# Moving the transposes of the next rows ahead of one quad's scores in TensorE's order

## The chip, the cores and the metric

The kernel runs on the 8 cores of one Trainium2 chip. Each core computes one of 8 batch items alone; no core waits for another. The metric is device time in microseconds (us) of the slowest core. The median of three runs before the change is 550.62 us (550.2 to 551.29).

Five engines of a core work side by side, each with its own instruction stream in a fixed order: TensorE (PE, matrix products; its weight loads are listed as PEld), VectorE (DVE), ScalarE (ACT), GpSimd (POOL) and SyncE (SP, which starts the DMAs). Semaphores hold an instruction back until another engine has delivered.

## The reference

The input is `x` (8, 256, 256) and a context of the same shape. Every product is float32.

```
x = x + cross_attention(layernorm(x), ctx)            # 16 heads of 16
x = x + stack(layernorm(x)):                          # 6 layers
        x = attn(shift_tokens(x)) + x                 # 16 heads of 64, window 64
        x = ffn(shift_tokens(x)) + x                  # layernorm, W1, a * gelu(gate), W2
x = x + cross_attention(layernorm(x), ctx)
x = x + silu-gated ffn(layernorm(x)), hidden 768

attn:  q, k, v = x @ Wqkv;  q, k = l2norm(q), l2norm(k), then rotary
       sim = q k^T * 8 inside a window, masked;  softmax;  out = probs @ v;  out @ Wo
```

The change touches the stack alone.

## The kernel before

The stack is `stack_phase`. The 256 rows of a batch item are two tiles of 128 rows. A layer of one tile is a *half*, numbered `s` from 0 to 11 (`HALVES` = 12; even `s` is tile 0 of layer s/2, odd `s` tile 1). The work of a half is cut into named steps. Each engine has a list of steps (`PE_ORDER` at L61, `DVE_ORDER`, `ACT_ORDER`, `POOL_ORDER`, `SP_ORDER`), and `half_steps` (L86) unrolls it: the list is gone through once for each n, and an entry `name.index.lag` does the step for half s = n - lag. One pass of the list for one n is called a half-step here. Halves are so overlapped: while one ends its feed-forward (lag 2), the next is in its attention (lag 1), and the one after that begins (lag 0).

The steps on PE that matter here, with the lines at which their matrix products are recorded:

- `w2.0` (L387): the second feed-forward product, 128 rows deep. Its result is added to the running rows `y` by DVE (`add_ffn`, L546), which raises `y_ready`.
- `turn.i` (L298): four 128x128 transposes of the probabilities of quad i (4 heads) into `ps_pt`. ACT copies them to `probsT` (L644).
- `scores.i` (L281 for even s, L287 for odd s): q k^T of quad i into the two banks `ps_sim0` and `ps_sim1`. Its weights fill 64 of the array's 128 rows (`64*128` in the trace), for odd s 64 rows and 64 columns (`64*64`). It waits for `tr_moved` and for `sim_masked`, since there is one pair of `ps_sim` banks for all quads: DVE has to have read the quad before (`mask`, L466, which also takes the maxima).
- `weigh.i` (L314 for even s, L316 and L317 for odd s): probabilities times values. Its weights fill all rows and 64 columns (`128*64`). It waits for `pt_moved`, the ACT copy of `turn.i`.
- `xt.0` (L349): two 128x128 transposes of the rows `y` of the half that begins. It waits for `y_ready` of the half two before, which is the same tile one layer before (L347). ACT copies the result (`turned_rows`, L595), DVE takes the remainder (`low_rows_turned`, L420), and `qk.0` (L265 to L267) needs both.

Products that stand between them (`qk`, `v`, `tr`, `xnt`, `hidden`, `w2`, `wo`) use the full 128 x 128 array (`128*128`).

In a half-step the row stretch around the change is `w2.0` of half n-2, `turn.0` and `scores.2` of n-1, `xt.0` of n, `weigh.0`, `turn.1`, `scores.3` of n-1, `qk.0` of n. DVE's list has at this place `w2.0`, `invert.1`, `mask.2`, `xt.0`, a weight's low part, `mask.3`. ACT's has `move.0`, `xt.0`, `outputs.0`, `exp.2`.

Of the kernel before, what the change touches and what calls it, by code (L numbers as in the profile page):

```python
# [48 lines left out]
def chain(text):  # L49

    work = []
    for word in text.split():
        name, idx, lag = word.split(".")
        work.append((name, int(idx), int(lag)))
    return work
# [4 lines left out]

PE_ORDER = chain("""wo.0.2 qk.1.1 weigh.1.2 turn.2.2 qk.2.1 weigh.2.2 turn.3.2 wo.1.2 tr.0.1 weigh.3.2 wo.2.2 wo.3.2 qk.3.1  # L61
    tr.1.1 v.0.1 scores.0.1 tr.2.1 v.1.1 xnt.0.2 scores.1.1 hidden.0.2 hidden.1.2 hidden.2.2 tr.3.1 w2.0.2
    turn.0.1 scores.2.1 xt.0.0 weigh.0.1 turn.1.1 scores.3.1 qk.0.0""")
DVE_ORDER = chain("""low.5.1 qk.2.1 norm_keys.0.1 wo.0.2 qk.3.1 row_stats.0.2 mask.0.1 norm_rows.0.2 xnt.0.2 mask.1.1
    invert.0.1 norm_keys.1.1 up.0.2 up.1.2 w2.0.2 invert.1.1 mask.2.1 xt.0.0 low.2.0 mask.3.1 low.3.0
    low.0.-1 invert.2.1 qk.0.0 invert.3.1 qk.1.0 low.1.-1 low.4.0""")
# [1619 lines left out]
```

## Time and profile before

| | |
|---|---|
| median of 3 runs | 550.62 us (550.2 to 551.29) |
| profiled execution, own time | 551.42 us |
| its span on the slowest core (7) | 549.6 us |
| spans of the 8 cores | 540.3 to 549.6 us |
| PE busy | 505.4 us, 92% |
| DVE, ACT, POOL busy | 356.4, 358.9, 310.7 us |

The profile is of one execution on its slowest core. A row of the timeline gives the start and the length of a merged run of like instructions, and in brackets how long the engine was idle before it and what ended that. Matrix products overlap in PE's pipeline, so the distance from one start to the next is what a step costs, and not its length. Scores of even halves are recorded at L281, of odd halves at L287; both forms are shown below.

### The profile page before, as it was taken

What the parts mean: (1) busy time and instruction counts of PE and PEld (TensorE: products, weight loads), DVE (VectorE), ACT (ScalarE), POOL (GpSimd) and SP (SyncE); (2) the same over time, 40 slices, a digit from 0 to 9 for tenths busy, and PEclk for the clock granted to TensorE, in tenths of its full rate; (3) what the DMA queues carried; (4) which work ended last, traced back from release to release, by engine and by line L of the source; (5) the groups of instructions that cost most, each with busy time, mean ns of one, the idle gap of its engine ahead of it and who ended that gap; (6) DMA issues with size and microseconds to landing.
All of it is one profiled execution on the core that took longest, in us unless ns stands there. A gap on an engine that the chain in (4) does not pass through costs nothing. (4 is left out here: it accounts for less than half of the span.)

```text
span 549.6 us, 11101 instructions; the slowest of 8 cores (540.3 to 549.6 us)
## 1 busy us (share of the span) xinstructions
PE 505.4 (92%) x3735; PEld 379.0 (69%) x3735; DVE 356.4 (65%) x1099; ACT 358.9 (65%) x961; POOL 310.7 (57%) x353
## 2 busy tenths in 40 slices
PE   6997898999999999999999999999999988789787
PEld 2665465777876877777787777777777766565466
DVE  2676664759768585867868596777858632375533
ACT  3397037688686878688686878778686861177512
POOL 1087385876747686676747867473757621226500
PEclk8999999999999999999999999999999998999899
DMA  8700090112451023512432024511333000500000
GB/s 221 237 1 2 16 329 20 45 38 79 158 197 59 9 81 149 210 45 78 159 136 93 28 78 159 212 44 49 110 135 120 2 2 6 210 1 2 0 2 21
DMA packets 13761, 48.68 MB, mean 89 GB/s; under 512 B 1940, under 2 KB 5384, under 8 KB 12168
## 3 DMA queue, kind: packets, MB, share of 16 engines
q1 hardware_dynamic: 13704, 47.96, 25.8%
q8 instruction: 31, 0.51, 0.4%
q14 instruction: 26, 0.21, 0.1%
HBM read 46.91 MB, written 0.26 MB: 86 GB/s over the span
## 5 line engine op out<-in xcount | busy, mean ns | idle before, releaser
L635 ACT ACTIVATE probs<-probs,nbias,rn 128x128 f32<-128x128 f32 x192 | 92.6, 486 | 7.6 <-DVE nbias L472 7.4
L725 POOL TENSOR_TENSOR probs<-probs,rinv 128x512 f32<-128x512 f32 x48 | 50.3, 1047 | 77.9 <-DVE rinv L478 77.9
L720 POOL TENSOR_TENSOR rn<-ssc,minus_half 128x8 f32<-128x8 f32 x48 | 85.5, 1781 | 4.0
L378 PE MATMUL ps_mm<-xnT,w 128*128 128x128 f32 (+1 forms) x528 | 63.3, 281 | 4.2 <-DVE xnT L509 4.2
L265 PE MATMUL ps_mm<-wh,xth 128*128 128x512 f32 x144 | 67.0, 465 | 0.0
L710 POOL TENSOR_TENSOR qk_tok<-qk_tok,rot_tmp 128x512 f32<-128x512 f32 x48 | 61.3, 1278 | 9.1 <-DVE rot_tmp L441 9.1
L378 PEld LDWEIGHTS ps_mm<-xnT,w 128*128 128x128 f32 (+1 forms) x528 | 61.4, 194 | 6.5 <-issue 6.5
L603 ACT ACTIVATE squares<-ps_mm 128x512 f32<-128x512 f32 x48 | 28.7, 597 | 51.5 <-PE ps_mm L267 51.5
L267 PE MATMUL ps_mm<-wh,xtl 128*128 128x512 f32 x144 | 57.0, 396 | 0.0
L266 PE MATMUL ps_mm<-wl,xth 128*128 128x512 f32 x144 | 56.9, 395 | 0.0
L466 DVE CUSTOM_DVE_ANT_0 probs<-ps_sim,mask 128x128 f32<-128x128 f32 x192 | 44.2, 286 | 17.4 <-PE ps_sim L281 13.6
L433 DVE TENSOR_TENSOR qk_tok<-ps_mm,rope 128x512 f32<-128x512 f32 x48 | 32.7, 681 | 25.0 <-issue 14.8
L329 PE MATMUL ps_wo<-wo,oT 128*128 128x256 f32 x192 | 48.7, 386 | 0.0
L540 DVE TENSOR_TENSOR wl<-raw,wh 128x1024 fp32r<-128x1024 f32 x33 | 47.5, 1452 | 0.0
L329 PEld LDWEIGHTS ps_wo<-wo,oT 128*128 128x128 f32 x192 | 34.4, 190 | 5.7 <-issue 1.2
L387 PE MATMUL ps_mm<-w,hid 128*128 128x256 f32 (+1 forms) x144 | 37.8, 396 | 0.2 <-DVE hid L518 0.2
L635 ACT ACTIVATION_READ_ACCUMULATOR probs<-probs,nbias,rn 128x1 f32 x192 | 36.4, 190 | 0.0
L441 DVE TENSOR_TENSOR rot_tmp<-ps_mm,rope 128x256 f32<-128x256 f32 x96 | 35.7, 412 | 0.0
L455 DVE TENSOR_TENSOR qk_tok<-qk_tok,rn 128x512 f32<-128x512 f32 x24 | 22.3, 930 | 19.8 <-POOL rn L720 19.6
L644 ACT COPY probsT<-ps_pt 128x512 f32<-128x512 f32 x48 | 28.4, 591 | 9.7 <-PE ps_pt L298 9.7
L588 ACT CAST wh<-raw 128x1024 fp32r<-128x1024 f32 x33 | 34.6, 1049 | 0.0
L448 DVE TENSOR_REDUCE ss<-squares 128x8 f32<-128x512 f32 x48 | 32.3, 673 | 0.0
(247 smaller groups left out, 1156.4 us busy)
## 6 DMA issues: line engine op xcount, KB each, us to landing
raw<-in_stack_w SPq DMA_DIRECT2D x30, 512.0 KB, 4.4
w<-in_stack_w SPq DMA_DIRECT2D x6, 1408.0 KB, 8.8
wo<-in_stack_w SPq DMA_DIRECT2D x6, 1024.0 KB, 5.1
w<-in_stack_w SPq DMA_DIRECT2D x6, 768.0 KB, 4.8
first_raw<-in_stack_w SPq DMA_DIRECT2D x6, 512.0 KB, 11.9
ffn_ints<-in_ffn_w SPq DMA_DIRECT2D x3, 768.0 KB, 7.0
raw<-in_c_w SPq DMA_DIRECT2D x3, 512.0 KB, 5.7
a_raw_w<-in_a_w SPq DMA_DIRECT2D x1, 768.0 KB, 7.4
```

What stands on the lines that cost most here:

```text
L265: pe.matmul(out[:], xth[:, k, tokens], wh[:, at, cols], start=k == 0, stop=False)
L266: pe.matmul(out[:], xth[:, k, tokens], wl[:, at, cols], start=False, stop=False)
L267: mm = pe.matmul(out[:], xtl[:, k, tokens], wh[:, at, cols], start=False, stop=k == KD - 1)
L329: mm = pe.matmul(ps_wo[:, 0:DIM], oT[:, s % 2, p, :], wo[:, layer(s) % 2, p, :], start=p == 0, stop=p == PAIRS - 1)
L378: mm = pe.matmul(out[0:width, j * P:(j + 1) * P], w1[:, k, f, 0:width], xnT[:, k, :], start=k == 0, stop=k == KD - 1)
L387: mm = pe.matmul(out[:, 0:DIM], hid[0:rows, f, :], w2[0:rows, f, :], start=i == 0, stop=i == FT - 1)
L466: mm = ve.tensor_tensor_reduce(out=probs[:, qd, c, :], in0=ps_sim[h][:, j, :], in1=mask[:, tile(s), :], scale=1.0, scalar=-1.0e30, op0=ALU ...
L540: ve.tensor_tensor(wl[:, at, :], raw[:, n % RAW_SLOTS, :], wh[:, at, :].bitcast(F32), ALU.subtract).then_inc(w_ready, 1)
L635: mm = sc.activation(probs[:, qd, c, :], probs[:, qd, c, :], ACT.Exp, bias=nbias[:, qd, c:c + 1], scale=rn[:, s % 2, 0, 4 * qd + c:4 * qd ...
L710: gp.tensor_tensor(qk_tok[:, idx, :], qk_tok[:, idx, :], rot_tmp[:, i % 2, :], ALU.add).then_inc(qk_rotated, 1)
L720: gp.tensor_tensor(rn[:, s % 2, which, heads], ssc[:, s % 2, which, heads], minus_half[:], ALU.pow).then_inc(rn_ready[which], 1)
L725: gp.tensor_tensor(probs[:, qd], probs[:, qd], rinv[:, qd, :].unsqueeze(2).broadcast_to([P, 4, P]), ALU.mult).then_inc(normed, 1)
```

## The change

In `PE_ORDER` the entry `xt.0.0` moves from behind `scores.2.1` to ahead of it. The lists of the other engines are as they were.

```diff
 PE_ORDER = chain("""...
-    turn.0.1 scores.2.1 xt.0.0 weigh.0.1 turn.1.1 scores.3.1 qk.0.0""")
+    turn.0.1 xt.0.0 scores.2.1 weigh.0.1 turn.1.1 scores.3.1 qk.0.0""")
```

On PE, in the half-step in which the scores are of an odd half (`y` are the running rows, `ps_pt` the turned probabilities, `ps_sim` the scores, `ps_o` the weighed values), this stands in a row before:

```order
L387 MATMUL ps_mm<-w,hid 128x256 x6
L298 MATMUL ps_pt<-ident,probs 128x128 x4
L287 MATMUL ps_sim<-kT,qT 64x128 x8
L349 MATMUL ps_mm<-ident,y 128x128 x2
L316 MATMUL ps_o<-probsT,v 64x64
L317 MATMUL ps_o<-probsT,v 64x64
```

and this after:

```order
L387 MATMUL ps_mm<-w,hid 128x256 x6
L298 MATMUL ps_pt<-ident,probs 128x128 x4
L349 MATMUL ps_mm<-ident,y 128x128 x2
L287 MATMUL ps_sim<-kT,qT 64x128 x8
L316 MATMUL ps_o<-probsT,v 64x64
L317 MATMUL ps_o<-probsT,v 64x64
```

The two transposes of `y` now stand directly behind the four transposes of the probabilities, which follow the product whose result goes into `y`; the scores stand directly ahead of the weighing.

On PE, in the half-step in which the scores are of an even half, the same as a difference:

```order
 L387 MATMUL ps_mm<-w,hid 128x256 x6
 L298 MATMUL ps_pt<-ident,probs 128x128 x4
-L281 MATMUL ps_sim<-kT,qT 128x128 x4
 L349 MATMUL ps_mm<-ident,y 128x128 x2
+L281 MATMUL ps_sim<-kT,qT 128x128 x4
 L314 MATMUL ps_o<-probsT,v 64x128 x4
 L298 MATMUL ps_pt<-ident,probs 128x128 x4
```

There are 11 such places (n = 1 to 11). DVE, ACT, POOL and SP keep all their rows and their order, and the number of instructions is the same.

## Rows read from the trace of the kernel before

**Rows 1.** Busy time by engine in the stack's steady stretch; then clock, DMA

```profile
106.00:468.00 362.00, 345.11 (x2733) 272.78 (x2732) 250.80 (x868) 269.81 (x704) 230.20 (x248) 1.00 0.27 93
```

**Rows 2.** PE's longest wait in sum: total us, times, longest us

```profile
PE ps_mm L370 <- DVE xn L499: 6.8, 11, 1.3
```

**Rows 3.** Timeline of PE, scores of an odd half: start us, us, what

```profile
249.92 0.60 PE L298 MATMUL ps_pt<-ident,probs 128*128 128x128 f32 x4
250.45 0.67 PE L287 MATMUL ps_sim<-kT,qT 64*64 64x128 f32 x16
251.05 0.44 PE L349 MATMUL ps_mm<-ident,y 128*128 128x128 f32 x2
251.41 0.34 PE L316 MATMUL ps_o<-probsT,v 128*64 128x64 f32 x4
...
252.66 0.67 PE L287 MATMUL ps_sim<-kT,qT 64*64 64x128 f32 x16
253.26 0.50 PE L265 MATMUL ps_mm<-wh,xth 128*128 128x512 f32 x1
```

**Rows 4.** Timeline of PE, scores of an even half

```profile
281.85 0.60 PE L298 MATMUL ps_pt<-ident,probs 128*128 128x128 f32 x4
282.38 0.72 PE L281 MATMUL ps_sim<-kT,qT 64*128 64x128 f32 x8
283.03 0.44 PE L349 MATMUL ps_mm<-ident,y 128*128 128x128 f32 x2
283.40 0.66 PE L314 MATMUL ps_o<-probsT,v 128*64 128x128 f32 x8
```

**Rows 5.** Timeline of PE's weight loads, the odd half of Rows 3

```profile
251.04 0.20 PEld L349 LDWEIGHTS ps_mm<-ident,y 128*128 128x128 f32 x2 [0.17 <-issue]
```

**Rows 6.** Timeline of PE: four transposes between full-array products

```profile
246.50 0.60 PE L363 MATMUL ps_mm<-ident,qk_tok 128*128 128x128 f32 x4
246.93 3.15 PE L387 MATMUL ps_mm<-w,hid 128*128 128x256 f32 x12
```

**Rows 7.** Timeline of PE, first attention: 64-row product, then full, then 32-column

```profile
33.68 0.50 PE L1042 MATMUL a_ps_sim<-a_stacked 64*128 64x256 f32 x2
34.11 1.25 PE L1053 MATMUL a_ps_pt<-ident,a_probs 128*128 128x128 f32 x8
...
44.11 0.50 PE L1042 MATMUL a_ps_sim<-a_stacked 64*128 64x256 f32 x2
44.54 1.07 PE L1066 MATMUL a_ps_o<-a_turned,a_v 128*32 128x256 f32 x16
```

**Rows 8.** Timeline of DVE, the odd half of Rows 3

```profile
250.12 0.42 DVE L546 TENSOR_TENSOR y<-ps_mm,y 128x256 f32<-128x256 f32 x1 [2.23 <-PE ps_mm L387]
...
252.11 0.08 DVE L466 DVE_READ_ACCUMULATOR2_ANT mx<- 128x1 f32 x1
...
252.31 0.48 DVE L420 TENSOR_TENSOR xtl<-ps_mm,xth 128x128 fp32r<-128x128 f32 x2
```

**Rows 9.** DVE's adds to y: count, ns shortest/median/longest, first and last start

```profile
L546 DVE TENSOR_TENSOR y<-ps_mm,y x12: 423/424/426, 123.5 to 468.8; 128x256 f32<-128x256 f32 x12
```

**Rows 10.** Timeline of DVE: the end of the row norm

```profile
239.71 0.34 DVE L499 TENSOR_SCALAR xn<-shifted,mv,rstd 128x128 f32<-128x128 f32 x1
```

**Rows 11.** Timeline of PE: what waits for it, and scores behind it

```profile
240.19 0.41 PE L370 MATMUL ps_mm<-ident,xn 128*128 128x128 f32 x2 [0.96 <-DVE xn L499]
240.53 0.67 PE L287 MATMUL ps_sim<-kT,qT 64*64 64x128 f32 x16
```

**Rows 12.** Timeline of ACT: copies of turned probabilities, n = 6 and n = 12

```profile
250.55 0.59 ACT L644 COPY probsT<-ps_pt 128x512 f32<-128x512 f32 x1 [0.34 <-PE ps_pt L298]
...
440.32 0.59 ACT L644 COPY probsT<-ps_pt 128x512 f32<-128x512 f32 x1 [1.05 <-PE ps_pt L298]
```

**Rows 13.** Timeline of PE: the weighing that waits for the second copy

```profile
440.96 0.34 PE L316 MATMUL ps_o<-probsT,v 128*64 128x64 f32 x4
```

**Rows 14.** Timeline of PE, the first such half-step (n = 1)

```profile
93.08 0.65 PE L298 MATMUL ps_pt<-ident,probs 128*128 128x128 f32 x4 [0.45 <-POOL probs L725]
```

## The prediction

> **What bounds the kernel now.** I read the stack's steady stretch by engine first, then PE's waits, then the timelines of PE, DVE and ACT around the moved step. PE is busy 345.11 of 362.00 us in the stack's steady stretch (95%), at a granted clock of 1.00 [rows 1]; the next engine, ACT, has 269.81. The largest wait of PE in the stack is that for the row norm, 6.8 us in 11 times [rows 2]. The transposes of `y` (L349) wait for nobody in this stretch. So PE's own order and what a step costs on it set the pace: a delay of PE comes out at the end unless a later wait takes it up.
>
> The distance from start to start is the price of a step. For an odd half [rows 3], counted from the start T of `turn.0` at 249.92:
>
> - `turn.0` to `scores.2`: 250.45 - 249.92 = 0.53
> - `scores.2` to `xt`: 0.60
> - `xt` to `weigh.0`: 0.36
> - so `weigh.0` starts at T + 1.49, `scores.3` at T + 2.74, `qk.0` at T + 3.34.
>
> For an even half [rows 4]: 0.53, then 0.65 (283.03 - 282.38), then 0.37, so `weigh.0` at T + 1.55 (283.40 - 281.85).
>
> **What the move saves on PE.** Where the array's use changes between full, 64 rows and 64 columns, the next weight load starts late: it stood idle 0.17 us before the load of L349 [rows 5]. Four transposes cost 0.43 where the next product uses the full array too [rows 6], and 0.53 where scores follow [rows 3]: 0.10 a change, and the first product after one is slower as well. Before, this stretch has four changes (to 64 rows, to full, to 64 columns, to full); after, three. Were there no wait, `weigh.0` would start at T + 0.43 + 0.32 + 0.60 = T + 1.35 in an odd half. The 0.32 is two transposes at 0.11 each (0.43 / 4) and 0.10 for the change. That is 0.14 less than 1.49; in an even half 0.43 + 0.32 + 0.65 = 1.40, 0.15 less. Over ten places this is 1.4 to 1.5 us.
>
> Does the change from scores to weighing still cost? In the first attention the same 64-row product of 256 columns is followed once by transposes on the full array (34.11 - 33.68 = 0.43) and once by a 32-column product (44.54 - 44.11 = 0.43) [rows 7]. From 64 rows to part of the columns costs what 64 rows to the full array does, and I take the full price. The other bound is that the neighbours cost nothing, 0.10 less a time. In the sum below that would still be worth nothing, as `scores.3` is then held by something else; it counts in rival A.
>
> **What it costs: the wait for y.** `xt` needs `y` with the feed-forward added. DVE's add starts at 250.12, having idled 2.23 us for PE's `w2.0`, and takes 0.42 [rows 8]: it ends at 250.54, T + 0.62. All 12 adds take 423 to 426 ns [rows 9], and this one can't be earlier, since it follows the end of `w2.0`, which ends as `turn.0` begins. Before, `xt` came at T + 1.13 (251.05), 0.51 behind the add. Now PE would be ready for it at T + 0.43, 0.19 ahead of the add's end. PE works in order, so `scores.2`, which has all its inputs, is queued behind the wait.
>
> The price from the end of a DVE result to the transposes that wait for it is read at the row norm, the same two transposes: `xn` ends at 239.71 + 0.34 = 240.05 [rows 10], L370 starts at 240.19 [rows 11]: 0.14. The shortest price in the trace is an ACT copy that ends at 440.32 + 0.59 = 440.91 [rows 12] with the weighing at 440.96 [rows 13]: 0.05. I take 0.15 (0.14 rounded up for the rounding of the rows), since it is the same kind of instruction behind the same kind of wait; 0.05 is kept as the lower end. Then:
>
> - `xt` at T + 0.62 + 0.15 = T + 0.77
> - `scores.2` 0.34 later, as scores behind the waiting transposes of the norm (240.53 - 240.19) [rows 11]: T + 1.11, which is 0.58 later than before
> - `weigh.0` 0.60 later: T + 1.71 in an odd half, 0.22 late; 1.11 + 0.65 = T + 1.76 in an even one, 0.21 late.
>
> The weighing's other input is no bound: the ACT copy of `turn.0` ends at 250.55 + 0.59 = T + 1.22 [rows 12]. In half-step n = 12, where no `xt` stands between, the weighing was held by just that copy and started 0.05 behind it [rows 12, 13].
>
> **What is late next.** `mask.2` on DVE starts when `scores.2` is done, so it moves by 0.58. It frees the `ps_sim` banks that `scores.3` needs. It ended at 252.11 + 0.08 = 252.19 [rows 8]; now at 252.77, and with 0.15 to PE `scores.3` can start at 252.92. PE itself would be there at 252.66 + 0.21 = 252.87. So 0.04 to 0.05 more on the 0.21: 0.25 late in all. Were the weighing 0.10 cheaper behind the scores, this bank would still hold `scores.3` until 252.92. `qk.0` needs `xtl`, which ended at 252.31 + 0.48 = 252.79 and moves by the same 0.58, since DVE does `mask.2` first: 253.37 + 0.15 = 253.52, against PE's 253.26 + 0.25 = 253.51. No more is added. `xth` on ACT comes earlier than before and helps nobody, since DVE is behind.
>
> **The sum.** Ten half-steps have the wait (n = 2 to 11); `xt` of halves 0 and 1 waits for no feed-forward. In n = 1 `turn.1`, behind the weighing, waits for POOL until 93.08 anyway [rows 14], so nothing moves: 0. Sum: 10 x 0.25 = 2.5 us slower. From there on each engine's work follows PE's, the norm's wait too, whose chain begins with `wo.3` of the same half. The profiled execution took 551.42, which gives 553.9; the median of the runs is 550.62, 0.8 lower, which gives 553.1 us, 0.45% slower.
>
> **Rivals.**
>
> A. *No wait of weight, fewer changes: faster.* If `y` were ready when PE gets to `xt` (in T + 0.43), the saving of 0.14 to 0.15 at ten places would stand: 550.62 - 1.5 = 549.1 us. For it: PE's streams overlap, and the lengths of matrix products are modelled. Against it: the add's start and end are DVE's, not modelled, and it ends 0.19 later. It decides from the point at which the add ends before T + 0.28 (0.43 less 0.15). If the half-array neighbours cost nothing as well, it would be 0.24 to 0.25 a place and 548.2 us.
>
> The Trainium skill ("TensorEngine Tiling (Array Packing)", Key Properties) says that changing the tiling mode, and not only the tile, drains TensorE. By that rule 64 rows to 64 columns is a change like any other, one of the four goes, and rival A gives 549.1 and not 548.2 us. The 0.17 us of the idle weight load [rows 5] and the two equal distances of [rows 7] agree with it.
>
> B. *A cheap wait.* With 0.05 in place of 0.15 `xt` is at T + 0.67, `weigh.0` 0.11 to 0.12 late, `mask.2` ends at 252.67 and `scores.3` may start at 252.72 to 252.82, so 0.12 to 0.16: 1.2 to 1.6 us, 551.8 to 552.2 us.
>
> C. *The delay is taken up later.* PE waits 6.8 us for the norm at 11 places, 0.6 each. If that wait hung on DMA or POOL and not on PE's own earlier work, 0.25 would vanish in it: 550.6 us. For it: 0.96 us of idle time at one such place [rows 11]. Against it: the chain to `xn` starts with the output product of the same pass, which comes behind the late place.
>
> D. *DVE's delay is not recovered.* `mask.2` is late by 0.58, and PE only by 0.25. If in the odd halves DVE had no gap until its next result for PE, PE would take on the whole 0.58 there: 5 x 0.58 + 5 x 0.25 = 4.2 us, 554.8 us. Against it: in the even halves, where no weight part stands between, DVE waits for `scores.3` again and is back in step.
>
> **How the numbers follow.** The forecast, 553.1, has 0.66; B 0.06; C 0.12; D 0.09; A 0.07. The forecast's own range is 552.3 to 553.8: 0.20 to 0.30 a place, and half a microsecond between medians of this kernel. The range for 8 in 10 reaches to B and toward C below, and halfway to D above: 551.2 to 554.2. About 0.2% is what a measurement of this kernel can tell from no change, here 1.1 us. Faster by more: A, 0.07. Within: C and a little of B, 0.13. Slower: the rest, 0.80.
>
> **What would show it.** In the changed kernel's profile: (1) a new wait in PE's list, L349 for DVE's `y` (L546), 10 times, each 0.17 (T + 0.77 less the end of `turn.0` at T + 0.60), 1.7 us in all; (2) `scores.2` at T + 1.11, `weigh.0` at T + 1.71 or 1.76; (3) `weigh.0` 0.60 or 0.65 behind `scores.2`, not less; (4) `scores.3` at T + 3.0 and `qk.0` at T + 3.6 (odd); (5) from one `turn.0` to the same one a layer later 0.5 us more. The prediction is wrong if L349 doesn't wait, or if it waits and the distance between equal places of two layers stays as it was.

## The result and the profile after

Over 20 runs of each, the changed kernel has a median of 553.32 us against 551.05 us for the kernel before. The ratio of the comparable runs is 1.0031, with a 95% interval of 1.0017 to 1.0044: slower by 0.9 to 2.4 us, the middle being 1.7. (In some runs one die had a lower clock and was up to 10% slower; these are left out of the ratios, without them the changed kernel's median is 553.04 us, and for e5, whose profile is of such a run, the cores of the other die are read.) The profiled execution took 553.47 us, with a span of 551.7 us on its slowest core.

The stack alone is a sharper measure, since the stretches ahead of it and behind it differ by 3 to 4 us from core to core. I measure from the last `w2.0` product of half 0 to that of half 10, which is the ten half-steps that wait, and take the median of the 8 cores: 316.12 us before, 318.64 after, 2.52 more.

The first part of the page of the changed kernel, answering to the busy times in the small table above:

```profile
span 551.7 us, 11082 instructions; the slowest of 8 cores (543.6 to 551.7 us)
...
PE 504.6 (91%) x3716; PEld 380.1 (69%) x3735; DVE 356.9 (65%) x1099; ACT 359.5 (65%) x961; POOL 310.6 (56%) x353
```

PE has the same work (a few of its records are missing) in a longer span. What was added is idle time. PE's waits in the changed kernel (total us, times, longest us):

```profile
PE ps_mm L370 <- DVE xn L499: 6.6, 11, 1.3
...
PE ps_mm L349 <- DVE y L546: 1.7, 10, 0.2
```

The second row is new: ten waits of 0.17 us for DVE's add to `y`. The first is that of [rows 2], which didn't shrink to make room for it. Here is the place itself, on PE, with the scores of an odd half (start us, length, what, and in brackets the idle time before); it answers to [rows 3]:

```profile
250.36 0.60 PE L298 MATMUL ps_pt<-ident,probs 128*128 128x128 f32 x4
251.13 0.41 PE L349 MATMUL ps_mm<-ident,y 128*128 128x128 f32 x2 [0.17 <-DVE y L546]
251.47 0.67 PE L287 MATMUL ps_sim<-kT,qT 64*64 64x128 f32 x16
252.07 0.34 PE L316 MATMUL ps_o<-probsT,v 128*64 128x64 f32 x4
...
252.73 0.66 PE L298 MATMUL ps_pt<-ident,probs 128*128 128x128 f32 x4
253.36 0.67 PE L287 MATMUL ps_sim<-kT,qT 64*64 64x128 f32 x16
253.96 0.50 PE L265 MATMUL ps_mm<-wh,xth 128*128 128x512 f32 x1
```

With T = 250.36: `xt` at T + 0.77, `scores.2` at T + 1.11, `weigh.0` at T + 1.71, `scores.3` at T + 3.00, `qk.0` at T + 3.60. Before, `scores.2` stood at T + 0.53, `weigh.0` at T + 1.49, `scores.3` at T + 2.74 and `qk.0` at T + 3.34.

With the scores of an even half, answering to [rows 4]:

```profile
282.56 0.60 PE L298 MATMUL ps_pt<-ident,probs 128*128 128x128 f32 x4
283.33 0.41 PE L349 MATMUL ps_mm<-ident,y 128*128 128x128 f32 x2 [0.17 <-DVE y L546]
283.67 0.71 PE L281 MATMUL ps_sim<-kT,qT 64*128 64x128 f32 x8
284.32 0.66 PE L314 MATMUL ps_o<-probsT,v 128*64 128x128 f32 x8
```

And DVE in the odd half, answering to [rows 8]:

```profile
250.56 0.42 DVE L546 TENSOR_TENSOR y<-ps_mm,y 128x256 f32<-128x256 f32 x1 [2.23 <-PE ps_mm L387]
...
252.28 0.29 DVE L466 CUSTOM_DVE_ANT_0 probs<-ps_sim,mask 128x128 f32<-128x128 f32 x1 [1.22 <-PE ps_sim L287]
...
253.13 0.08 DVE L466 DVE_READ_ACCUMULATOR2_ANT mx<- 128x1 f32 x1
...
253.33 0.48 DVE L420 TENSOR_TENSOR xtl<-ps_mm,xth 128x128 fp32r<-128x128 f32 x2
```

The add ends at 250.98, T + 0.62, as before. `mask.2` waits 1.22 us for its scores, where it waited 0.63, and ends at 253.21, T + 2.85 against T + 2.27. It frees the banks for `scores.3`, which starts 0.15 behind it, at 253.36.

### The profile page after: what moved, and what is told of

Its sections match the earlier page's. It is cut to its first block and busy times, and to the rows that moved or that the text cites. A ratio compares the mean times of both kernels' runs of the same rounds, so it can differ in the third digit from the quotient of the medians.

```text
span 551.7 us, 11082 instructions; the slowest of 8 cores (543.6 to 551.7 us)
## 1 busy us (share of the span) xinstructions
PE 504.6 (91%) x3716; PEld 380.1 (69%) x3735; DVE 356.9 (65%) x1099; ACT 359.5 (65%) x961; POOL 310.6 (56%) x353
## 5 line engine op out<-in xcount | busy, mean ns | idle before, releaser
L455 DVE TENSOR_TENSOR qk_tok<-qk_tok,rn 128x512 f32<-128x512 f32 x24 | 22.3, 929 | 19.8 <-POOL rn L720 19.6
```

## The experiments

Places are medians over the half-steps of the slowest core (for e5 of core 5), in us from T, the start of `turn.0` (odd and even is the half of the scores). For small differences the length of a whole half-step serves, from one `w2.0` to the next: the odd one as a median over the cores, the even one as the shortest found, because its wait for the row norm varies by some 0.7 us from one pass to the next. The stretch is the median of the 8 cores, and carries that variation too.

| kernel | `xt` | `weigh.0` odd, even | `scores.3` odd, even | half-step odd, even | stretch |
|---|---|---|---|---|---|
| before | 1.13, 1.18 | 1.50, 1.55 | 2.75, 2.72 | 31.94, 30.96 | 316.12 |
| changed | 0.77 | 1.71, 1.76 | 3.00, 2.98 | 32.20, 31.22 | 318.64 |
| e1 fixed rows, changed | 0.44 | 1.35, 1.39 | 2.64, 2.62 | 31.84, 30.86 | 315.41 |
| e2 fixed rows, before | 1.13, 1.18 | 1.50, 1.55 | 2.75, 2.72 | 31.95, 30.97 | 316.43 |
| e3 y wait first | 0.68 | 1.65, 1.69 | 2.94, 2.92 | 32.15, 31.16 | 318.55 |
| e4 handover first | 0.77 | 1.71, 1.76 | 2.96, 2.93 | 32.16, 31.18 | 318.14 |
| e5 `xt` behind `weigh` | 1.94, 1.86 | 1.28, 1.28 | 2.74, 2.67 | 32.05, 31.01 | 316.93 |
| e6 late wait first, before | 1.13, 1.18 | 1.50, 1.54 | 2.75, 2.72 | 31.97, 30.84 | 315.81 |
| e7 all waits, changed | 0.68 | 1.65, 1.69 | 2.90, 2.87 | 32.12, 30.99 | 317.65 |

### e1: the changed order without the wait for y

```diff
-                if s >= TILES:
-                    pe.wait_ge(y_ready, s - TILES + 1)
+                still = rope_base[:].rearrange("p a t d -> p (a t d)")
                 for k in range(KD):
-                    mm = pe.transpose(out[:, k * P:(k + 1) * P], y[:, t * DIM + k * P:t * DIM + (k + 1) * P], ident[:])
+                    mm = pe.transpose(out[:, k * P:(k + 1) * P], still[:, k * P:(k + 1) * P], ident[:])
```

> The changed kernel, but the two transposes of xt read a fixed table (the rotary table) in place of y and wait for no feed-forward; the attention of each layer so works on other numbers, all else is as it was. T is the start of turn.0, and the stack's stretch is the time from the last w2.0 product of half 0 to that of half 10 (ten half-steps), median of the 8 cores: 316.1 us before, 318.6 after. Theory 1 (the wait for y costs, the changes of the array's use give back): xt at T + 0.43, scores.2 at T + 0.75, weigh.0 at T + 1.35 (odd) and T + 1.40 (even); scores.3 is then held by mask.2, whose scores come 0.22 later than before, at T + 2.64 in place of 2.74, so 0.105 a place less than before: stretch 315.1 us, 1.0 us under before. Rival (the order itself costs, through the later scores.2 or a dearer neighbourhood): the stretch stays above 316.1 us though nothing waits for y. Rival (scores and weighing side by side cost nothing): weigh.0 0.50 behind scores.2 in odd halves, not 0.60.

The stack of e1, and of its control e2, so computes something else than the reference; the two serve for the times alone.

PE in this kernel, an odd half:

```profile
250.00 0.60 PE L298 MATMUL ps_pt<-ident,probs 128*128 128x128 f32 x4
250.43 0.38 PE L348 MATMUL ps_mm<-ident,rope_base 128*128 128x128 f32 x2
250.75 0.67 PE L287 MATMUL ps_sim<-kT,qT 64*64 64x128 f32 x16
251.34 0.34 PE L316 MATMUL ps_o<-probsT,v 128*64 128x64 f32 x4
...
252.64 0.67 PE L287 MATMUL ps_sim<-kT,qT 64*64 64x128 f32 x16
```

Every place came as theory 1 had it: T + 0.43, 0.75, 1.34 and 2.64. The stretch is 0.7 us under the kernel before and 1.0 under its control e2; expected was 1.0. Each half-step is 0.10 shorter in the odd and in the even ones, which is the 1.0 us over ten; the median of the stretch carries the norm's variation. The whole kernel has a ratio of 0.9974 (0.9953 to 0.9996) to the kernel before. So the order is not dear in itself. Without the wait it is worth about 1 us, and the wait turns that into a loss of 2.5. The scores stand 0.60 ahead of the weighing (251.34 - 250.75, rounded), as they stood ahead of the transposes in [rows 3]: the neighbour that uses half the array too is not a cheaper one.

### e2: the control

The same edit in the kernel before.

> The kernel before with the same fixed table in xt and no wait for y: the control. Theory 1: y was always ready in time, so nothing moves: xt at T + 1.13 (odd) and T + 1.18 (even), stretch 316.1 us. Rival (the fixed table or the missing wait instruction is itself worth time): 315.6 us or less, and the run before must be read with that taken off.

Nothing moved: the same places, and half-steps within 0.01. The stretch is 0.3 us longer all the same, so that a difference of 0.3 between two stretches means nothing by itself. One execution took 551.19 us. The fixed table and the missing wait are worth nothing by themselves, so e1 may be read against the kernel before.

### e3: the wait for y stands first

```diff
+            if use == "xt" and s >= TILES:
+                pe.wait_ge(y_ready, s - TILES + 1)
             wait_bank(use, idx, s)
             ...
-                if s >= TILES:
-                    pe.wait_ge(y_ready, s - TILES + 1)
```

> The changed kernel with the two waits ahead of xt exchanged: the one for y stands first and the one for the bank behind it. Theory 1 with a price of the wait that hangs on its place (0.15 where it is a semaphore instruction of its own in the queue, 0.05 where the product carries it): xt at T + 0.67, scores.2 at T + 1.02, weigh.0 at T + 1.61 and 1.66, scores.3 at T + 2.91, stretch 318.6 - 0.9 = 317.7 us. Rival (0.15 is the price from DVE to PE in any case, as every wait of PE for DVE showed it, and 0.05 is ACT's): xt stays at T + 0.77, stretch 318.6 us.

PE, an odd half, and then PE's weight loads there:

```profile
251.24 0.60 PE L298 MATMUL ps_pt<-ident,probs 128*128 128x128 f32 x4
251.91 0.44 PE L349 MATMUL ps_mm<-ident,y 128*128 128x128 f32 x2
252.28 0.67 PE L287 MATMUL ps_sim<-kT,qT 64*64 64x128 f32 x16
```

```profile
251.91 0.20 PEld L349 LDWEIGHTS ps_mm<-ident,y 128*128 128x128 f32 x2 [0.32 <-DVE y L546]
252.28 0.21 PEld L287 LDWEIGHTS ps_sim<-kT,qT 64*64 64x64 f32 x8 [0.17 <-issue]
```

`xt` comes at T + 0.68, 0.09 earlier, but `scores.2` then stands 0.37 behind it and not 0.34, so only 0.06 is left. In the changed kernel the first weight load starts 0.03 ahead of its product:

```profile
251.10 0.20 PEld L349 LDWEIGHTS ps_mm<-ident,y 128*128 128x128 f32 x2 [0.38 <-issue]
```

against 251.13 for the product. Here load and product start together, and the second product comes later for it. The rival that 0.15 is DVE's price falls: the same signal from the same engine costs 0.06 or 0.15, by where the wait stands.

The changed kernel's trace also shows in what form it waits. Of the waits ahead of `xt` the first, for the bank, is carried by the weight load of L349; the second, for `y`, is an instruction of its own in PE's queue (count, ns shortest/median/longest, first and last start):

```profile
L347 PEldq EVENT_SEMAPHORE  x10: 51/51/51, 122.7 to 410.4; - x10
```

It starts 0.05 behind the add's end and takes 0.05. In e3 this instruction is gone, and the weight load itself carries the wait for `y`.

The expected size was too large: 0.06 a half-step (32.15 and 31.16 against 32.20 and 31.22), 0.6 us over ten, and not 0.9. The median stretch shows 0.1 of it, within its scatter. The whole kernel's ratio to the kernel before, 1.0061 (1.0034 to 1.0088), is no lower than that of the changed kernel; the two intervals overlap, and 0.6 us is less than they can tell.

### e4: the handovers of mask.2 and xtl first

```diff
-            pe.wait_ge(tr_moved, ...)
-            if g:
-                pe.wait_ge(sim_masked, g)
+            if qd == 3:
+                pe.wait_ge(sim_masked, g)
+            pe.wait_ge(tr_moved, ...)
+            if g and qd != 3:
+                pe.wait_ge(sim_masked, g)
```

and, for `qk.0`, the wait for `xtl_ready` moved ahead of the one for its bank.

> The changed kernel with the waits of scores.3 (for mask.2) and of qk.0 (for xtl) put first among the waits of their step. It tests the last 0.04 of the sum. Theory 1: scores.3 is held by mask.2 and qk.0 by xtl, each at 0.15 behind DVE; at 0.05 both fall away, scores.3 comes at T + 2.96 (odd) and 2.94 (even) in place of 3.00 and 2.98, stretch 318.6 - 0.4 = 318.2 us. Rival (scores.3 stands at what PE's own queue allows, and nothing hands over late): T + 3.00 and 318.6 us as in the changed kernel.

```profile
253.00 0.65 PE L301 MATMUL ps_pt<-ident,probs 128*128 128x128 f32 x4
253.58 0.67 PE L290 MATMUL ps_sim<-kT,qT 64*64 64x128 f32 x16
254.18 0.50 PE L266 MATMUL ps_mm<-wh,xth 128*128 128x512 f32 x1
```

These rows are of PE in an odd half (L301 is `turn.1`, L290 `scores.3`). `scores.3` follows `turn.1` by 0.58, as it did in the kernel before (0.59), and by 0.63 in the changed kernel (253.36 - 252.73). So 0.045 of each half-step's delay was the handover of the score banks by `mask.2`, and it is gone. `qk.0` stands 0.60 behind `scores.3` in both, so the wait for `xtl` had no price of its own. The half-steps are 32.16 and 31.18 in place of 32.20 and 31.22, and the stretch is 0.50 us shorter. One execution took 550.89 us. The rival falls.

A second way to this end, two sets of scores side by side in each of the two banks, was not tried. PE would then write a bank while DVE reads it, and no run here shows what that does.

### e5: xt behind the weighing

```diff
-    turn.0.1 scores.2.1 xt.0.0 weigh.0.1 turn.1.1 scores.3.1 qk.0.0""")
+    turn.0.1 scores.2.1 weigh.0.1 xt.0.0 turn.1.1 scores.3.1 qk.0.0""")
```

> PE's order is turn.0, scores.2, weigh.0, xt.0, turn.1: scores and weighing side by side as in the changed kernel, one change of the array's use fewer, but xt comes when y has long been ready. Theory 1 (what costs in the changed kernel is the wait for y, and what is late behind xt has its own price): no wait at xt; weigh.0 at T + 1.28, held by the ACT copy of turn.0; xt at T + 1.94 (odd) and 1.86 (even), turn.1 at T + 2.21 and 2.14, scores.3 at T + 2.74 and 2.67. Then xtl is late: qk.0 at T + 3.48 and 3.40 in place of 3.34 and 3.37. Stretch 316.1 + 5 x 0.14 + 5 x 0.04 = 317.0 us. Rival (the neighbourhood of scores and weighing is dear, whatever stands ahead): weigh.0 later than T + 1.28, or the step after it. Rival (xtl is in time): scores.3's gain stands, 315.9 us.

The numbers here are of cores 4 to 7. PE of core 5, an odd half, and then DVE there:

```profile
248.38 0.60 PE L298 MATMUL ps_pt<-ident,probs 128*128 128x128 f32 x4
248.91 0.67 PE L287 MATMUL ps_sim<-kT,qT 64*64 64x128 f32 x16
249.66 0.34 PE L316 MATMUL ps_o<-probsT,v 128*64 128x64 f32 x4
...
250.32 0.44 PE L349 MATMUL ps_mm<-ident,y 128*128 128x128 f32 x2
...
251.85 0.47 PE L265 MATMUL ps_mm<-wh,xth 128*128 128x512 f32 x1
```

```profile
251.26 0.49 DVE L420 TENSOR_TENSOR xtl<-ps_mm,xth 128x128 fp32r<-128x128 f32 x2 [0.41 <-ACT xth L595]
```

Scores and weighing are neighbours here, and PE waits for no `y`. The weighing comes at T + 1.28, held by the ACT copy, and `scores.3` where it was or 0.05 earlier. Then the price shows that was foreseen: DVE waits 0.41 for `xth`, `xtl` ends at 251.75, and `qk.0` starts at T + 3.47 in place of 3.34 (in an even half at 3.44 in place of 3.37; expected was 3.40). The stretch is 316.93 us (expected 317.0), 0.8 over the kernel before. So `xt` has to stand behind the add and ahead of the time at which `qk.0` wants its result. Of the three places tried, the one of the kernel before is the only one that meets both.

### e6: the waits of xnt and hidden in the kernel before

```diff
+            if use == "xnt" and s < HALVES - 1:
+                pe.wait_ge(xn_ready, s + 1)
+            elif use == "hidden":
+                pe.wait_ge(xnf_ready, s + 1)
             wait_bank(use, idx, s)
```

(and the same waits are taken out where they stood, behind that for the bank).

> The kernel before, with the order of waits exchanged ahead of xnt (for xn) and hidden (for xnT): the wait that ends last stands first, the one for the bank behind it. No step moves. Theory 1 (a wait in PE's queue costs 0.15 behind the producer, one that the product carries 0.05, of which 0.03 is lost again as the weights aren't loaded ahead, as the y wait showed): xnt and hidden each start 0.09 earlier behind DVE and the step behind them 0.06 earlier, 0.12 a half-step, 1.2 us of the stretch: 314.9 us, and about 1.4 us of the whole, ratio 0.9974. Rival (the gain is taken up, since the norm's wait is set by the shifted rows' DMA or DVE's queue further on): 316.1 us and ratio 1.000.

PE from the norm's transposes to `w2.0`, first the kernel before, then this one (a half-step in which the scores behind the norm are of an even half):

```profile
271.78 0.41 PE L370 MATMUL ps_mm<-ident,xn 128*128 128x128 f32 x2 [0.21 <-DVE xn L499]
272.12 0.71 PE L281 MATMUL ps_sim<-kT,qT 64*128 64x128 f32 x8
273.10 5.14 PE L378 MATMUL ps_mm<-xnT,w 128*128 128x128 f32 x44 [0.27 <-DVE xnT L509]
278.38 0.66 PE L363 MATMUL ps_mm<-ident,qk_tok 128*128 128x128 f32 x4
```

```profile
272.05 0.44 PE L374 MATMUL ps_mm<-ident,xn 128*128 128x128 f32 x2
272.42 0.71 PE L281 MATMUL ps_sim<-kT,qT 64*128 64x128 f32 x8
273.31 5.17 PE L381 MATMUL ps_mm<-xnT,w 128*128 128x128 f32 x44 [0.18 <-DVE xnT L512]
278.77 0.66 PE L367 MATMUL ps_mm<-ident,qk_tok 128*128 128x128 f32 x4 [0.29 <-DVE hid L521]
```

Each wait is 0.09 shorter, as expected. But in one half-step of two the next step, `tr.3` (L363, here L367), waits for its bank, which DVE frees with `hid`. From the norm's transposes to `tr.3` it was 278.38 - 271.78 = 6.60 and is now 278.77 - 272.05 = 6.72. The transposes start 0.09 earlier, so `tr.3` comes 0.03 later than before: the whole gain is taken up. DVE comes to `hid` straight from a product with `rn` (L455 before, L458 here), for which it waits for POOL; this begins 4.06 behind the norm's transposes before (275.84) and 4.19 behind them here (276.24). So `hid` hangs here on what POOL delivers, and not on the step that came earlier. The other half-steps keep their 0.12 (30.84 against 30.96). Over five pairs of half-steps the two together are some 0.5 us, and the stretch is 0.3 shorter, which is no more than its scatter; expected was 1.2. The expectation was wrong by a later wait that it didn't look for, though the half-step's rows show it. The whole kernel has a ratio of 0.9975 (0.9951 to 0.9999). It is the only kernel here, besides e1 with its fixed rows, whose interval lies under 1, and only just. The ratio's middle is 1.4 us, the places account for 0.3 to 0.5. The interval, 0.1 to 2.7 us, holds that too, so these runs don't show that there is more to explain.

### e7: the move with all its waits cheap

The changed kernel with the edits of e3, e4 and e6.

> The changed kernel with all four exchanges together: for y ahead of xt, for mask.2 ahead of scores.3, for xtl ahead of qk.0, and those of xnt and hidden. It asks whether the move pays once its waits are cheap. Theory 1: xt at T + 0.68, scores.2 at T + 1.05, weigh.0 at T + 1.65 and 1.69, scores.3 at T + 2.89 and 2.87 with nothing held by mask.2, so 0.15 a place later than in the kernel before, less 0.12 for xnt and hidden: stretch 316.1 + 1.5 - 1.2 = 316.4 us, and 1.5 us over the kernel before with cheap xnt and hidden waits. Rival (the move's loss was the price of its waits): stretch at or under that of the other, 314.9 us.

Places as expected: `weigh.0` at T + 1.65 and 1.69, `scores.3` at T + 2.90 and 2.87. The half-steps are 0.15 longer than those of e6 (32.12 against 31.97, 30.99 against 30.84). The stretch is 1.8 us over e6's; expected was 1.5. Its own length, 317.65 us, is 1.2 over the 316.4 expected, as the gain of 1.2 at `xnt` and `hidden` was not to be had. The ratio to the kernel before is 0.998 (0.9956 to 1.0004). The slowest core's time can't tell e7 from e6, whose ratio is 0.9975; the half-steps and the stretch can. The move loses with cheap waits too, since PE still stands idle until `y` is there.

## Why the prediction was right, and where it was not

**The wait for y.** Foreseen: `xt` at T + 0.77 with 0.17 of idle time ahead of it, ten times, 1.7 us in all. Measured: just that. That this wait makes the loss is shown by e1, which takes it away and ends 0.10 a half-step under the kernel before, with e2 as control. The two half-steps of a layer are together 0.51 us longer in the changed kernel, where the prediction's sign of being right was 0.5.

**The price of 0.15.** It was taken from the norm's transposes [rows 10, 11], and held to 0.01. Rival B's 0.05, from an ACT copy, didn't come, but e3 shows that it was no matter of the engine. A wait whose signal comes last costs 0.15 where it stands behind another in the code of its step and 0.06 where it stands first. The row chosen was the right one, for its wait stands second as that for `y` does, but the reason given, the same kind of instruction behind the same kind of wait, was not the one that counts; so far the 0.15 was in part luck. The trace of the kernel before shows as much without an experiment. In the last half, products that keep PE busy stand between the bank's wait and the one for `xn`, and there the very transposes of [rows 11] start 0.05 to 0.06 behind DVE:

```profile
456.98 0.34 DVE L499 TENSOR_SCALAR xn<-shifted,mv,rstd 128x128 f32<-128x128 f32 x1
...
457.37 0.44 PE L370 MATMUL ps_mm<-ident,xn 128*128 128x128 f32 x2 [1.33 <-DVE xn L499]
```

B's sum (0.12 to 0.16 a place) was too small even for that case: e3's half-steps are 0.20 longer than before, because the scores then come 0.37 behind `xt`, and the banks' handover adds its part.

**The changes of the array's use.** Foreseen without the wait: 0.14 to 0.15 less up to the weighing. e1 has 0.15 and 0.15. Of the two half-array neighbours the prediction took the full price. e1 and the changed kernel both have 0.60 between scores and weighing, the same as between scores and the full-array transposes before, so this is settled on this kernel's own products. The Trainium skill ("TensorEngine Tiling (Array Packing)", Key Properties) says that changing the tiling mode drains TensorE. The trace agrees: the full price was paid here too.

**What is late next.** Foreseen: `scores.3` held by `mask.2`, 0.04 to 0.05 more, and `qk.0` level with it. Measured 3.00 and 3.60; e4 takes 0.045 away by the order of the waits for this handover.

**Rival C, the delay taken up by the norm's wait.** The wait is 6.6 us in 11 times, 6.8 before; the medians over the 8 cores, which lie between 5.9 and 7.3, are 6.45 and 6.55. It took up at most 0.2 of the 2.5 us. **Rival D, DVE not back in step.** `turn.2` in the odd halves comes at T + 8.10 against 7.85, 0.25 later and not 0.58: DVE was back.

**The sum.** 2.5 us in the stack, measured 2.52. For the whole kernel the medians give 2.3, or 2.0 with 553.04, and the comparison 1.7, with an interval up to 2.4; the forecast of 2.5 lies just beyond its upper end. The mean of the 8 spans is steadier than the slowest of them. Over the changed kernel's runs in the ratio it is 548.2 us; for the kernel before it is 545.8 over the 18 such runs beside e1 and 546.3 over the 10 beside e6 (the spans of the 20 runs beside the changed kernel are not on record). That is 1.9 to 2.4 us. By the same mean e1 has 544.8, which is 1.0 under the kernel before beside it, e6 545.4 and e7 546.7. The term that could be off is what lies outside the ten half-steps, costed at 0. In n = 1 `turn.1` starts 3.08 behind `turn.0` in both kernels, so nothing moved there, as foreseen. From the start to half 0's `w2.0` the cores need 119.0 to 123.2 us before and 119.2 to 122.2 after; behind the last `w2.0` 78.5 to 82.3 and 78.3 to 81.7. The slowest core of a run is one with long ends, so up to 0.8 us may hide there. That fits chance, as no place outside was found to move, but how much of it is chance stays open.

## What to carry to other kernels

Before a step is moved ahead of work that was ready, find the end of what feeds it and take off the queue's price. Here 0.19 us between the add's end and PE's arrival, with 0.15 on top, outweighed a saving of 0.15. When such a move makes its neighbour late, follow that neighbour to the next place where it hands something over, as the score banks here. And where a step has several waits, put the one that ends last first, then look at the next step for who takes up the gain; it was 0.06 us a wait here where nobody did.

## What the runs showed of the hardware

- The place of a wait in PE's queue has a price: from the end of DVE's add to the start of the transposes it was 0.146 us with the wait for `y` second and 0.056 with it first. About a third of the difference goes to the weight load, which starts 0.03 ahead of its product in the first case and with it in the second.
- A change of the array's use from 64 rows to 64 columns costs what one from 64 rows to the full array costs: `scores.2` to its successor is 0.60 (odd) and 0.65 (even) in both cases. In an odd half the next weight load starts 0.17 us late either way.
- What can be saved in front of a long step isn't kept if the step's successor waits for a chain of its own: the first feed-forward product came 0.15 us earlier in e6, and PE stood idle for 0.29 in place of 0.14 us before `tr.3`.
